# A patch transformer with FP4 blocks: another order of the calls on all engines, another share of the quantizing steps

**Profiler page.** One profiled execution on the slowest core, in us unless ns is written; L12 is line 12 of the kernel. 1 busy time (PEld: TensorE's weight loads), 2 busy tenths in 40 slices (PEclk: granted clock), 3 DMA queues, 4 the chain that ended last, 5 costly groups with the idle time before them and its releaser, 6 DMA issues.

```text
span 63.1 us, 1047 instructions; the slowest of 8 cores (61.9 to 63.1 us)
## 1 busy us (share of the span) xinstructions
PE 54.3 (86%) x292; PEld 38.6 (61%) x292; DVE 50.3 (80%) x151; ACT 36.7 (58%) x90; POOL 39.5 (63%) x79
## 2 busy tenths in 40 slices
PE   0799949899989995989969799979999999999910
PEld 0799938668866793768765533434467278766800
DVE  0046699985999999999999999999999999894210
ACT  0745935014069989999089886793472956643100
POOL 5602068096699589838989998139989949516000
PEclk9999999999999999999999999999999999999999
DMA  0796999999983000000000000000000000002021
GB/s 0 167 197 171 329 253 260 319 333 366 320 302 145 7 10 5 5 5 0 0 0 0 0 0 0 0 0 0 0 0 0 10 0 0 0 0 72 5 74 42
DMA packets 2277, 5.36 MB, mean 85 GB/s; under 512 B 424, under 2 KB 992, under 8 KB 2144
## 3 DMA queue, kind: packets, MB, share of 16 engines
q1 hardware_dynamic: 2048, 5.26, 28.8%
q10 hardware_dynamic: 224, 0.04, 0.4%
HBM read 5.00 MB, written 0.30 MB: 84 GB/s over the span
## 4 chain that ended last, share of the span: by engine, by line
DVE 44%; PE 16%; ACT 10%; DMA 9%; POOL 8%; issue 7%; SPq 1%; DVEq 0%; ACTq 0%
DMA gu_nat<-in_w_gate_up 9%; DVE bank L686 5%; PE bank L1023 4%; DVE bank L696 4%; ACT q_abs L541 3%; DVE gu_nat L702 3%; PE bank L1044 3%; DVE q_abs L710 3%; DVE mixed L769 3%; DVE hid L702 3%; PE bank L1145 3%; DVE hid L832 3%; PE bank L1149 2%; DVE q_scale L336 2%; ACT xt L490 2%
## 5 line engine op out<-in xcount | busy, mean ns | idle before, releaser
L1088 PE MATMUL bank<-gu_full,x_full 128*111 128x512 f32 (+3 forms) x24 | 10.1, 563 | 0.5 <-ACT x_full L550 0.5
L997 PE MATMUL bank<-ident 128*128 128x128 f32 x42 | 7.2, 348 | 2.0 <-POOL cst L351 2.0
L1023 PE MATMUL bank<-w_t,patch_t 128*111 128x256 f32 (+2 forms) x36 | 8.4, 384 | 0.3 <-DMA patch_t<-in_patches 0.3
L997 PEld LDWEIGHTS bank<-ident 128*128 128x128 f32 x42 | 7.0, 261 | 2.1 <-POOL cst L351 2.0
L1088 PEld LDWEIGHTS bank<-gu_full,x_full 128*111 128x111 f32 (+1 forms) x24 | 4.1, 180 | 5.6 <-issue 4.3
L1044 PE MATMUL bank<-mixed,att_t 128*128 128x111 f32 (+1 forms) x48 | 7.2, 303 | 0.2 <-issue 0.2
L1044 PEld LDWEIGHTS bank<-mixed,att_t 128*128 128x128 f32 x48 | 6.6, 190 | 1.2 <-issue 1.1
L1023 PEld LDWEIGHTS bank<-w_t,patch_t 128*111 128x111 f32 (+2 forms) x36 | 5.8, 166 | 2.4 <-DMA patch_t<-in_patches 0.5
L329 POOL TENSOR_TENSOR gu_nat<-gu_nat,q_scale 128x768 f32<-128x768 f32 (+1 forms) x4 | 5.5, 1384 | 2.0 <-DVE gu_nat L729 1.9
L541 ACT ACTIVATE q_abs<-gu_nat 128x768 bf16<-128x768 f32 (+1 forms) x4 | 3.2, 789 | 5.5 <-DVE gu_nat L702 5.5
L1145 PE MATMUL bank<-dn_t,h_dqt 128*111 128x256 f32 (+3 forms) x24 | 6.1, 383 | 0.0
(11 more groups left out here) (106 smaller groups left out, 126.7 us busy)
## 6 DMA issues: line engine op xcount, KB each, us to landing
gu_nat<-in_w_gate_up SPq DMA_DIRECT2D x3, 384.0 KB, 6.4
att_t<-in_w_mix SPq DMA_DIRECT2D x1, 1024.0 KB, 13.3
w_t<-in_w_embed SPq DMA_DIRECT2D x2, 384.0 KB, 8.6
dn_nat<-in_w_down SPq DMA_DIRECT2D x1, 704.0 KB, 14.4
patch_t<-in_patches SPq DMA_DIRECT2D x1, 363.0 KB, 10.1
patch_t<-in_patches SPq DMA_DIRECT2D x1, 333.0 KB, 8.7
gu_nat<-in_w_gate_up SPq DMA_DIRECT2D x1, 256.0 KB, 3.2
patch_t<-in_patches SPq DMA_DIRECT2D x1, 192.0 KB, 10.5
```

The source lines that it names most:

```text
L997: nc.tensor.matmul(banks[bank][:, 0:P], ident[:, :], ident[:, :], start=True, stop=True)
L1023: last = nc.tensor.matmul(ps[0:n, 0:C], patch_t[:, at:at + n], w_t[:, c, :], start=False, stop=(c == FC - 1))
L1088: last = nc.tensor.matmul(both(ps[0:n, 0:2 * cn]), x_full[:, j, k, 0:n], both(gu_full[:, k, :])[:, :, c0:c0 + cn], start=(k == 0), stop=(k ...
```

**Starting point.**

- time, median of 3 runs: 64.97 us (64.74 to 65.19)
- the profiled execution's own time: 64.96 us
- its span, slowest core: 63.1 us (61.9 to 63.1 over the cores)
- granted TensorE clock: 1.0 on seven cores, 0.994 on one
- busy: DVE, PE, POOL, ACT: 50.3, 54.3, 39.5, 36.7 us
- engines on the chain that ended last: DVE 44%, PE 16%, ACT 10%, DMA 9%, POOL 8%
- DMA moved: 5.36 MB, nearly all in the first 20 us

**Task.**

```python
h = concat([cls, patches @ W.T + b]) + pos_enc
u = layernorm(h); xt = layernorm(u) * ln_w + ln_b; x_prev = shift(xt)
K, V = (xt * m + x_prev * (1 - m)) @ W.T            # for k and v
R = sigmoid((xt * mr + x_prev * (1 - mr)) @ Wr.T)
S = scan(state * sigmoid(time_decay) + K)
h = h + u + (R * (S * exp(time_first) + K) * V) @ Wo.T
x = layernorm(h)
h = h + fp4_linear(silu(fp4_linear(x, w_gate)) * fp4_linear(x, w_up), w_down)

def fp4_quant_dequant(x):                            # on both operands of fp4_linear
    scale = max(max(abs(block of 16)) / 6, 1e-12)
    return GRID[searchsorted(MID, abs(x / scale))] * sign(x) * scale
```

**Change tried.** Three things. The calls of every engine stand in another order, and so do the bank jobs. On SyncE the down weights are loaded ahead of the mixing weights. And quantizing steps change engine: block scales on POOL for units 2, 5, 8, 10, 12, 13, 14, 16 instead of 0, 4, 8, 12, 15, 16, and the steps magic to dequant as the calls of the diff say (6, 9 and 16 rounded on DVE, for example, 11 dequantized on POOL, 15 on DVE). No function changes.

```diff
@@ -83,7 +83,7 @@
 
 
 
-SCALED_BY_POOL = (0, 4, 8, 12, 15, 16)
+SCALED_BY_POOL = (2, 5, 8, 10, 12, 13, 14, 16)
 
 EPS = 1e-5
 
@@ -99,13 +99,13 @@
 STAT_BANK = 4
 
 BANK_JOBS = {
-    0: [("wt", 0, 1), ("v", 1), ("wt", 3, 0), ("gu", 0, 2), ("gu", 1, 2), ("ht", 1, 0), ("ht", 1, 1)],
-    1: [("em", 2), ("ht", 0, 0)],
-    2: [("r", 0), ("zt", 1), ("wt", 1, 0), ("r", 1), ("wt", 2, 0), ("wt", 3, 1), ("gu", 0, 1), ("dt", 1), ("dn", 0), ("ht", 2, 0)],
-    3: [("zt", 0), ("k", 0), ("zt", 2), ("wt", 1, 1), ("wt", 2, 1), ("gu", 0, 0), ("xt", 2), ("ht", 0, 1), ("ht", 2, 1)],
-    5: [("wt", 0, 0), ("v", 0), ("k", 1), ("xt", 1), ("gu", 1, 1), ("dt", 0), ("ht", 0, 2), ("ht", 1, 2), ("dn", 2)],
-    6: [("em", 0), ("xt", 0), ("gu", 1, 0), ("gu", 2, 0), ("dn", 1)],
-    7: [("em", 1), ("gu", 2, 1), ("dt", 2)],
+    0: [("wt", 0, 1), ("zt", 1), ("wt", 1, 1), ("r", 1), ("wt", 2, 1), ("wt", 3, 1), ("gu", 0, 2), ("gu", 2, 0)],
+    1: [("wt", 0, 0), ("zt", 0), ("k", 0), ("zt", 2), ("k", 1), ("xt", 1), ("dt", 1), ("dt", 2), ("ht", 1, 1), ("ht", 2, 0)],
+    2: [("em", 0), ("wt", 2, 0), ("wt", 3, 0), ("gu", 1, 1), ("ht", 1, 0), ("ht", 2, 1)],
+    3: [("r", 0), ("wt", 1, 0), ("xt", 0), ("gu", 0, 0), ("xt", 2), ("gu", 2, 1), ("ht", 0, 1), ("dn", 1)],
+    5: [("em", 2), ("gu", 1, 2), ("ht", 0, 2), ("ht", 1, 2), ("dn", 2)],
+    6: [("em", 1), ("dt", 0), ("ht", 0, 0)],
+    7: [("v", 0), ("v", 1), ("gu", 0, 1), ("gu", 1, 0), ("dn", 0)],
 }
 
 
@@ -303,8 +303,8 @@
             load_patches(1)
             load_part(3)
             load_patches(2)
+            load_down()
             load_mixing()
-            load_down()
             store(0)
             store(1)
             store(2)
@@ -401,48 +401,42 @@
 
             constants()
             selection()
-            block_scale_p(0)
             round_by_m(0)
+            block_scale_p(2)
             back_by_m(0)
-            dequant(1)
             dequant(0)
             ln1_small(0)
-            back_by_m(2)
+            dequant(1)
             ln1_small(1)
             ln1_small(2)
             dequant(2)
             round_by_m(3)
+            block_scale_p(5)
             ln3_small(0)
-            block_scale_p(4)
             back_by_m(3)
             dequant(3)
-            round_by_m(6)
-            back_by_m(6)
-            dequant(6)
             ln3_small(1)
-            back_by_m(4)
+            dequant(4)
             ln3_small(2)
             block_scale_p(8)
-            dequant(4)
+            back_by_m(5)
+            block_scale_p(10)
+            round_by_m(8)
             dequant(5)
-            round_by_m(8)
             back_by_m(8)
             dequant(8)
-            round_by_m(9)
             block_scale_p(12)
-            back_by_m(9)
-            round_by_m(10)
+            dequant(9)
+            block_scale_p(13)
             back_by_m(10)
-            dequant(9)
+            dequant(11)
             dequant(10)
+            block_scale_p(16)
+            block_scale_p(14)
+            dequant(12)
             round_by_m(13)
-            dequant(12)
-            block_scale_p(16)
-            block_scale_p(15)
             dequant(13)
-            dequant(15)
-            round_by_m(16)
-            back_by_m(16)
+            dequant(16)
 
         @block.scalar
         def _(act):
@@ -595,74 +589,74 @@
             load_vectors()
             decay_tables()
             magnitude(0)
-            first_factors()
             magnitude(1)
             magnitude(2)
+            weights_full(0, 0)
             norm(0)
-            residual(0)
+            first_factors()
             affine(0)
-            weights_full(0, 0)
+            weights_full(0, 1)
             own_part(0, 0)
             own_part(0, 2)
             own_part(0, 1)
             magnitude(3)
             norm(1)
+            residual(0)
+            norm(2)
+            affine(1)
             receptance(0)
-            norm(2)
-            weights_full(0, 1)
-            affine(1)
             affine(2)
             own_part(1, 0)
-            weights_full(1, 0)
-            residual(2)
             own_part(1, 1)
             own_part(1, 2)
-            residual(1)
+            weights_full(1, 0)
+            magnitude(4)
             weights_full(1, 1)
             x_norm(0)
+            keep_residual(0)
             receptance(1)
+            residual(1)
+            weights_full(2, 0)
+            weights_full(2, 1)
             magnitude(6)
+            residual(2)
             silu_table()
-            keep_residual(0)
-            magnitude(4)
-            weights_full(2, 1)
-            weights_full(2, 0)
+            weights_full(3, 0)
             x_out(0)
             weights_full(3, 1)
             x_norm(1)
-            weights_full(3, 0)
             magnitude(5)
+            gate(0, 0)
             magnitude(7)
             x_norm(2)
             gate(0, 1)
+            x_out(1)
             keep_residual(1)
-            gate(0, 0)
-            x_out(1)
-            keep_residual(2)
             gate(0, 2)
             magnitude(8)
             gate(1, 0)
+            keep_residual(2)
             magnitude(9)
+            magnitude(10)
             gate(1, 1)
             magnitude(11)
-            magnitude(10)
             x_out(2)
+            down_out(0)
+            down_out(1)
             gate(1, 2)
+            h_out(0, 0)
             gate(2, 1)
-            down_out(0)
             magnitude(12)
-            down_out(1)
             magnitude(13)
-            h_out(0, 0)
             gate(2, 0)
             h_out(0, 1)
+            magnitude(14)
             h_out(0, 2)
+            h_out(1, 0)
             down_out(2)
-            magnitude(14)
-            h_out(1, 0)
             magnitude(15)
+            h_out(1, 1)
             magnitude(16)
-            h_out(1, 1)
             h_out(1, 2)
             h_out(2, 0)
             h_out(2, 1)
@@ -842,140 +836,142 @@
                                         ALU.add).then_inc(free[bank], 1)
 
             block_max(0)
+            others()
+            block_scale(0)
             block_inverse(0)
             scaled(0)
             block_max(1)
+            magic(0)
             block_scale(1)
-            magic(0)
             block_inverse(1)
+            block_max(2)
             scaled(1)
-            block_max(2)
-            round_fused(1)
-            block_scale(2)
-            back_fused(1)
             block_inverse(2)
             scaled(2)
-            magic(2)
+            round_fused(1)
+            round_fused(2)
+            back_fused(1)
             embed_stats(0)
-            others()
             embed_mean(0)
             embed_variances(0)
             block_max(3)
             block_scale(3)
-            round_by_m(2)
+            back_fused(2)
+            block_inverse(3)
             embed_stats(1)
-            block_inverse(3)
+            scaled(3)
             embed_mean(1)
-            scaled(3)
+            block_max(4)
             embed_variances(1)
             mix(0, 0)
+            embed_stats(2)
+            block_scale(4)
+            embed_mean(2)
             mix(0, 2)
-            embed_stats(2)
-            embed_mean(2)
             embed_variances(2)
             mix(0, 1)
+            scan(0)
             magic(3)
-            scan(0)
             sum_and_key(0)
+            block_max(5)
             times_value(0)
-            block_max(5)
+            block_inverse(4)
             times_receptance(0)
-            block_max(4)
+            scaled(4)
             mix(1, 0)
             mixing_stats(0)
+            mix(1, 1)
             mixing_mean(0)
+            mix(1, 2)
             mixing_variance(0)
-            mix(1, 1)
-            mix(1, 2)
+            block_inverse(5)
             scan(1)
+            sum_and_key(1)
+            times_value(1)
             block_max(6)
-            sum_and_key(1)
             block_scale(6)
-            block_scale(5)
+            times_receptance(1)
             block_inverse(6)
-            times_value(1)
             scaled(6)
-            times_receptance(1)
-            magic(6)
-            block_inverse(4)
-            scaled(4)
+            round_fused(4)
             mixing_stats(1)
+            round_fused(6)
             mixing_mean(1)
-            block_inverse(5)
+            back_fused(6)
             mixing_variance(1)
-            magic(4)
+            dequant(6)
             mixing_stats(2)
-            round_by_m(4)
+            back_fused(4)
             scaled(5)
             block_max(7)
             mixing_mean(2)
             block_scale(7)
+            mixing_variance(2)
             block_inverse(7)
-            mixing_variance(2)
+            magic(5)
             scaled(7)
-            round_fused(5)
+            round_by_m(5)
             round_fused(7)
             back_fused(7)
             dequant(7)
-            back_fused(5)
             block_max(8)
+            hidden(0, 0)
```

(67 more changed lines are left out.)

**After the run.** Slower: a run takes 3.9% more time than it did.

| | before | changed |
|---|---|---|
| time, median | 65.08 us (4 runs) | 67.88 us (67.07 to 68.19, 4 runs) |
| ratio | | 1.0386, 95% interval 1.0265 to 1.0507 |
| the profiled execution's own time | 64.96 us | 67.75 us |
| its spans over the cores | 61.9 to 63.1 us | 64.1 to 66.0 us |
| busy: DVE, PE, POOL, ACT | 50.3, 54.3, 39.5, 36.7 us | 52.7, 54.4, 33.6, 37.2 us |

The ratio is taken over the executions in the chip's undisturbed state, three of the four after the change, so it is not 67.88 / 65.08. The forecast was 65.2 us, at most 66.5.

What follows compares the result with a forecast made beforehand. VectorE (DVE) was taken to bound the kernel until shortly after 56 us, then a short TensorE tail. Added work 1.5, less 0.4 taken back, less 1.6 idle, plus 0.7 tail gave +0.2 us: 65.2 us, range 63.7 to 66.5.

Steps and rivals of the forecast that it cites:

- DVE bounds the kernel until shortly after 56 us: From weight part 1 landing at 6.9 us, DVE was taken as the limit: busy 27.1 of 28.2 us in two windows.
- the sum is DVE work added less idle removed: Whole kernel: DVE work added, less DVE idle removed, plus what the tail gains or loses; +0.2 us in all.
- unit 6 rounded on DVE: Unit 6 rounded and dequantized wholly on DVE: two fused steps and a product, less a magic; +1.0 us.
- Unit 2 goes fused: Unit 2's rounding on DVE takes the fused form, ahead of turn_h(1,2); +0.4 us of added DVE work.
- Removed idle: DVE waits to vanish: 0.9 us before magic(2), 0.15 for others(), about 0.5 around POOL block scales at 54 us; together 1.6.
- The mixing weights land last: Last load, landing near 21.3 instead of 19.5 us; TensorE waits some 0.3 us before project(0,k), while DVE does other work.
- The tail grows by 0.7 us: The end of the kernel, after dequant(14) on DVE through the last products, takes about 4.8 us against 4.1.
- its added terms as listed: DVE work: unit 6 +1.0, 9 +0.6, 10 +0.4, 2 +0.4, 4 and 5 about 0, 11 -0.5, block scales -0.3; written +1.5 us.

**Why the prediction was wrong.**

The main cause: one DVE step, the last rounding step of weight part 2, was placed where POOL multiplies weight part 1 by its scales, and the two excluded each other. The step took 2.46 us instead of 0.96. TensorE's first product with the mixing weights waited for what DVE makes behind it, TensorE stood still for 1.8 us, and four of eight cores in one execution, seven in another, then ran at half of the full clock for about 3 us. On one chip, with that one call moved four places down and nothing else, the time fell from 68.12 to 65.99 us, where the kernel before takes 65.55: 2.13 of the 2.57 us lost. With the step left as it was and only TensorE's gap filled with products that nobody uses, so that no core fell to half, it took 66.81. By these medians the half clock carries 1.3 us, the late step itself 0.8, and 0.4 is left for all the rest of the reordering.

The medians are of four executions each for the changed kernel (66.65 to 68.52 us) and the filled one, so the split holds to some tenths of a microsecond. Two other readings agree with it. In the one execution of the changed kernel in which no core's mean clock was below 0.97 it took 66.65 us, near the filled one's 66.81 and 0.7 above the kernel with the call moved. And in the profiled executions the first gate and up product starts at 39.0 us on the changed kernel's four half-clock cores, at 37.8 on its other four, and, on another chip with the call moved, at 36.9 on the six cores that kept the full clock: 1.3 us for the clock, 0.8 for the late step.

Point by point:

- *DVE bounds the kernel until shortly after 56 us, and the sum is DVE work added less idle removed.* In the changed kernel this does not hold beyond the first gate and up product (37.4 to 39.3 us). From there on the chain is TensorE's own, nearly without a gap, and 23.0 us long on every core. There the added DVE work (unit 6 rounded on DVE, +1.0 us by the forecast) cost nothing; it made the product early. Putting units 6 and 9 back on POOL, with the step moved, gave 70.5 us against 65.7 for before on that chip.
- *Unit 2 goes fused, +0.4 us.* This is the step that failed. The price came from the duration of the fused form where it stood alone. The forecast did not ask what POOL would be doing at its new place. It measured +1.5 us more: 0.95 us for round_fused(2), as priced, but 2.46 for back_fused(2). The trace of the kernel before held the hint: one fused step of the hidden tiles took 0.82 us for its usual 0.35 beside a POOL product of 0.72.
- *Removed idle: the 0.9 us before magic(2).* It went, but round_fused(1), which filled it, was itself held for 0.6 us (1.52 for 0.95) by the POOL product of part 0. So this term was worth 0.3, not 0.9.
- *The mixing weights land last, near 21.3 us; TensorE waits some 0.3 us, which DVE covers.* They landed at 20.4 us and were not the last: the mixed tokens were made at 22.0. The wait was 1.8 us. With the loads in their old order TensorE began no earlier, and the kernel took 68.6 us. The forecast had no term for what a gap in TensorE does to its clock, 1.3 us here.
- *The tail grows by 0.7 us.* It did not. From turn_h(1,2) to the end of the last product it took 3.9 us against 4.0 before, because DVE's last steps ran beside TensorE's queue. Everything from the first gate and up product on shrank by 0.9 us.

That leaves a sum that closes. The first gate and up product comes 1.3 us later than before with the step moved (37.0 against 35.7 us, means of the cores), the rest is 0.9 us shorter, together +0.4: the 0.44 us measured. The forecast of +0.2 was near the kernel without the collision by luck: ahead of turn_h(1,2) it had -0.5 us (its added terms as listed give +1.6, not the +1.5 written) where that kernel shows +0.55, and behind it +0.7 where it shows -0.14. What makes up the remaining 1.3 us was not tried. The traces show where to look: 0.8 of it is there when the first product with the mixing weights begins (21.3 against 20.5 us). block_max(4), 0.85 us of DVE work, now stands ahead of the mixed tokens, round_fused(1) is still held for 0.6, and on two of the eight cores the mixing weights landed no earlier than the tokens were made.

The Trainium skill, GPSIMD Engine Reference, section 1, Specifications, says that GpSimd's SBUF interfaces are shared with VectorE, with contention for DVE instructions that have two SBUF inputs or run in a 2-port mode. These traces agree: held were fused steps, whose two inputs lie in SBUF, and magic, a step with one input (0.33 us alone, up to 1.87); scaled(2), whose second input lies in PSUM, took 0.95 us beside the same POOL product that held round_fused(1) to 1.52. That magic runs in such a mode no run here shows. The Trainium skill, TensorE: Matmul & The Clock Gate, Part 1, The HAM clock gate, names 1.2 and 2.4 GHz as the states of an idle and a busy array; these traces agree: the cores that fell showed 0.5, half of full speed, after 1.4 to 2.7 us of idle near 22 us. Not all cores with such a gap fell, and some stretches show 0.81, which is neither.

**What to carry to other kernels.**

When a DVE step whose inputs both lie in SBUF is moved, look at what POOL does at its new place: a POOL product there can add up to its own length to the step (1.50 us here), and the busy time of neither engine says so, since the held time is counted as busy. Compare the duration of one instruction with that of its twins of the same form; a sum of a product's and a step's length is the sign. Then follow the late step to TensorE: a gap there can cost more through a lower clock afterwards than the lateness itself does (1.3 against 0.8 us here), and on eight cores the one that falls sets the time.

**What the runs showed of the hardware.**

- DVE and POOL held each other, for up to the length of a whole instruction. 0.96 us of DVE work begun 0.15 us ahead of a POOL product of 1.50 us ended after it, at 2.46 us; a 0.33 us step took 1.56 to 1.87 us; and POOL's pair of products grew from 2.52 to 3.23 us when DVE's product got in first. Small POOL operations are held too: one of 0.19 us took 0.99 beside a DVE rounding step in the kernel before.
- With its second input in PSUM the same DVE product, at the same place, took 0.95 us and held nobody.
- A gap of 1.8 us in TensorE near 22 us was followed by half of the full clock for about 3 us on four of eight cores in one execution, and gaps of 1.4 to 1.8 us on seven of eight in another; with the loads in their old order (1.6 to 2.7 us) it was five of eight, and a gap of 1.9 us near 38 us was followed by it on seven of eight. After gaps of 1.03 to 1.08 us near 27 us three of eight fell. In two executions of the kernel with the call moved, where the gap was 0.5 to 1.0 us, none did. The gap alone does not decide it: gaps of up to 1.9 us near 9 us were followed by no fall.
- The same kernel thus spread over 66.65 to 68.52 us on one chip, where the kernel with the call moved spread over 65.69 to 66.54.
